# A shorter path to the first row maxima, and the last batch's post-attention work in pieces, in a fused AdaLN, attention and grouped-linear kernel

### What does this kernel compute?

```python
# x [8, 1024, 256] f32; 16 heads of 16; DC = 64; every batch b has its own W1[b], b1[b], W2[b], b2[b]
mod = (silu(c) @ wmod).reshape(8, 6, 1, 256)
sa, ca, ga, sb, cb, gb = (mod[:, i] for i in range(6))
ga = (2 * (ga >= 0) - 1) * maximum(abs(ga), 0.25)      # gb likewise
h = layernorm(x) * (1 + ca) + sa
Q = (h @ W_dq) @ W_uq; c_kv = h @ W_dkv; K = c_kv @ W_uk; V = c_kv @ W_uv
attn = softmax(causal(Q K^T / sqrt(16)))               # per head
x = x + ga * ((attn V) @ W_o)
h = layernorm(x) * (1 + cb) + sb
x = x + gb * ((h @ W1[b].T + b1[b]) @ W2[b].T + b2[b]) # two linear layers, no function between them
```

### What was edited?

At the start, the ones in three rows of `ks` come from a DMA that spreads a small row that VectorE sets, and no longer from a GpSimd memset. `x` of batch 0 is loaded in two halves. The Q and K projections run by halves of the tokens, outermost, and the parts of the first group of heads are stored and loaded by those halves: the loads of the first half wait for its own store, and the other heads' rows are stored after them.

At the end, the sums of batch 7 are inverted and multiplied in as four pieces: groups 0 and 1, group 2, and the two token halves of group 3. The first three go through while the attention still runs; the fourth has a DMA of its own and is multiplied in by VectorE. The inverses are spread into tiles that are free by then, and `xa`, which still holds the batch's input, takes the place of the reloaded residual. The layer norm's moments, its normalisation (on VectorE in the epilogue), the bias, the linear layers and the store of the output are done by halves of the tokens. In the other batches ScalarE normalises as before.

```diff
...
-    UPS = [[("up", t, w, i) for w in range(2) for i in range(QH)] for t in range(2)]
+    UPS = [[("up", t, w, i) for i in range(QH) for w in range(2)] for t in range(2)]
...
-    EPILOGUE = tasks_of("post")
+    HALVES = range(QH)
+    EPILOGUE = W12 + [BIAS] + ATTN_OUT + [task for i in HALVES for task in LN2_T[i * KD:(i + 1) * KD] + FFN[i * QB // 2:(i + 1) * QB // 2]]
...
-    PRODUCER.update({task: LN2_T[-1] for task in FFN})
+    PRODUCER.update({task: LN2_T[task[-1] // (QB // 2) * KD + KD - 1] for task in FFN})
...
         x1 = w1
+        x1_last = xa
+        inv_last = (cqT, hT[:, 1, :])
...
+        piece_rows = ((0, 2 * GH * T), (2 * GH * T, 3 * GH * T), (3 * GH * T, 3 * GH * T + GH * QB), (3 * GH * T, 3 * GH * T + GH * QB))
+        def piece_of(rows_d, p):
+            if p < 2:
+                return rows_d[(0, 2 * GH)[p]:(2 * GH, 3 * GH)[p], :]
+            return rows_d[3 * GH:4 * GH, :].rearrange("h n -> (h n)").rearrange("(i h n) -> i h n", i=QH, h=GH)[p - 2]
...
         def split(eng, ops, a, phase, t):
-            for w in range(2):
-                for i in range(QH):
-                    n = (t * 2 + w) * QH + i
+            for i in range(QH):
+                for w in range(2):
+                    n = (t * QH + i) * 2 + w
...
-            sp.dma_start(xa[:], x_v[:, 0:T]).then_inc(s["x_loaded"], 16)
+            sp.dma_start(xa[:, 0:QB, :], x_v[:, 0:QB]).then_inc(s["x_half_loaded"], 16)
+            sp.dma_start(xa[:, QB:T, :], x_v[:, QB:T]).then_inc(s["x_loaded"], 16)
             sp.dma_start(wmod_s, wmod.rearrange("(k p) n -> p k n", p=P)).then_inc(s["loaded_wmod"], 16)
+            sp.wait_ge(s["ones_row"], 1)
+            sp.dma_start(ks[ROWS:ROWS + 3, :, :], parts[0:3, 0, 0, :].rearrange("p (o n) -> p o n", o=1)
+                         .broadcast_to([3, H, S])).then_inc(s["k_ones"], 16)
...
             def store_parts(a, t):
                 for w in range(2):
-                    sp.wait_ge(s["split_step"], a * 24 + (t * 2 + w + 1) * 6 + 6)
+                    sp.wait_ge(s["split_step"], a * 24 + (t * 4 + 3 + w) * 3 + 6)
                     sp.dma_start(parts_d[w, t].rearrange("g r n -> r g n"), parts[:, w, :, :])\
+                      .then_inc(s["parts_stored"], 16)
+            HR = GH * DK
+            def store_first(i):
+                sp.wait_ge(s["split_step"], (i + 1) * 6 + 6)
+                for w in range(2):
+                    sp.dma_start(parts_d[w, 0, :, 0:HR, i * NQ:(i + 1) * NQ].rearrange("g r n -> r g n"),
+                                 parts[0:HR, w, :, i * NQ:(i + 1) * NQ]).then_inc(first_stored[i], 16)
+            def load_first(i):
+                sp.wait_ge(first_stored[i], 32)
+                for w in range(2):
+                    for block, part in enumerate((Q_PART, K_PART)[w]):
+                        sp.dma_start((qs, ks)[w][block * DK:(block + 1) * DK, 0:GH, i * NQ:(i + 1) * NQ],
+                                     parts_d[w, 0, part, 0:HR, i * NQ:(i + 1) * NQ].rearrange("(h d) n -> d h n", d=DK))\
+                          .then_inc(first_loaded[i], 16)
...
+            def store_second_rows():
+                for w in range(2):
+                    sp.dma_start(parts_d[w, 0, :, HR:P, :].rearrange("g r n -> r g n"), parts[HR:P, w, :, :])\
                       .then_inc(s["parts_stored"], 16)
...
+            def store_half(i):
+                b, g = B - 1, G - 1
+                sp.wait_ge(s["u_taken"], b * G * QH + g * QH + i + 2)
+                cols = slice(i * NQ, (i + 1) * NQ)
+                for j in range(GH):
+                    sp.dma_start(piece_of(sums_d, 2 + i)[j:j + 1, :], us[j * VC + DK:j * VC + DK + 1, g % 2, cols])\
+                      .then_inc(half_sums_stored[i], 16)
+                for j in range(GH):
+                    h = g * GH + j
+                    sp.dma_start(uc[h % HT * DK:(h % HT + 1) * DK, h // HT, cols],
+                                 us[j * VC:j * VC + DK, g % 2, cols]).then_inc(half_u_stored[i], 16)
+            def load_piece(p):
+                b = B - 1
+                if p == 0:
+                    for parity in range(2):
+                        sp.wait_ge(sums_stored[parity], b * H * 8 + GH * 16 + 16)
+                elif p == 1:
+                    sp.wait_ge(sums_stored[0], b * H * 8 + 2 * GH * 16 + 16)
+                else:
+                    sp.wait_ge(half_sums_stored[p - 2], GH * 16)
+                if p == 3:
+                    sp.wait_ge(inv_made[2], 1)
+                a, z = piece_rows[p]
+                sp.dma_start(sums[a:z, :], piece_of(sums_d, p).rearrange("h (c n) -> (h c) n", n=P)).then_inc(sums_in[p], 16)
+            def invert_piece(p):
+                a, z = piece_rows[p]
+                sp.wait_ge(inv_made[p], 1)
+                sp.dma_start(piece_of(inv_d, p).rearrange("h (c n) -> (h c) n", n=P), inv[a:z, :]).then_inc(inv_out[p], 16)
+                sp.wait_ge(inv_out[p], 16)
+                width = S if p < 2 else NQ
+                q0 = NQ if p == 3 else 0
+                h0, nh = ((0, 2 * GH), (0, GH), (GH, GH), (GH, GH))[p]
+                rows = piece_of(inv_d, p).rearrange("h (o n) -> h o n", o=1).broadcast_to([nh, DK, width])
+                sp.dma_start(inv_last[min(p, 1)][h0 * DK:(h0 + nh) * DK, q0:q0 + width], rows).then_inc(inv_in[p], 16)
+            def store_last(i):
+                sp.wait_ge(*taken(epilogue, FFN[(i + 1) * QB // 2 - 1]))
+                sp.dma_start(out_v[:, (B - 1) * T + i * QB:(B - 1) * T + (i + 1) * QB], x1_last[:, i * QB:(i + 1) * QB, :])\
+                  .then_inc(s["out_stored"], 16)
             def load_residual(p, phase):
...
                 store_group(b, 1)
+                if not pre:
+                    load_piece(0)
                 if pre:
                     load_stacks(b + 1, 1)
                     store_parts(b + 1, 1)
                 max_rows(b, 3)
                 load_b1(b, phase, post)
+                if not pre:
+                    invert_piece(0)
                 store_group(b, 2)
+                if not pre:
+                    load_piece(1)
                 if pre:
                     load_stacks(b + 1, 2)
                 if post:
                     store_out(b - 1, phase)
                 load_post(b)
+                if not pre:
+                    store_half(0)
+                    load_piece(2)
+                    invert_piece(1)
+                    invert_piece(2)
                 if pre:
...
-            store_parts(0, 0)
-            load_stacks(0, 0)
+            store_first(0)
+            store_first(1)
+            load_first(0)
+            store_second_rows()
+            load_first(1)
             load_stacks(0, 1)
...
             max_rows(0, 0)
             each_batch(iteration)
-            store_group(B - 1, G - 1)
-            load_sums(B - 1)
-            sp.wait_ge(s["scratch_ready"], epilogue.base)
-            inverses(B - 1)
-            load_residual(B - 1, epilogue)
-            store_out(B - 1, epilogue)
-            sp.wait_ge(s["out_stored"], B * 16 + 16)
+            store_half(1)
+            load_piece(3)
+            invert_piece(3)
+            for i in HALVES:
+                store_last(i)
+            sp.wait_ge(s["out_stored"], B * 16 + 32)
...
+            pool.sem_inc(stack_loaded[0], 192)
...
+            def normalise_piece(p):
+                b = B - 1
+                pool.wait_ge(inv_in[p], 16)
+                if p == 0:
+                    for parity in range(2):
+                        pool.wait_ge(us_stored[parity], b * H * 8 + GH * 16 + 16)
+                elif p == 1:
+                    pool.wait_ge(us_stored[0], b * H * 8 + 2 * GH * 16 + 16)
+                else:
+                    pool.wait_ge(half_u_stored[0], GH * 16)
+                if p > 0:
+                    pool.wait_ge(normed, p)
+                k = min(p, 1)
+                rows = slice(*((0, P), (0, P // 2), (P // 2, P))[p])
+                cols = slice(0, S if p < 2 else NQ)
+                nc.gpsimd.tensor_tensor(uc[rows, k, cols], uc[rows, k, cols], inv_last[k][rows, cols], ALU.mult)\
+                  .then_inc(normed, 1)
+            def rstd_half(i):
+                tiles = slice(i * QB, (i + 1) * QB)
+                pool.wait_ge(half_var[i], 1)
+                if i == 0:
+                    pool.wait_ge(normed, 3)
+                nc.gpsimd.tensor_tensor(rstd[:, 1, tiles], var[:, 1, tiles], half[:, tiles], ALU.pow).then_inc(half_rstd[i], 1)
+            def add_bias_half(i):
+                pool.wait_ge(s["bias_ready"], B)
+                pool.wait_ge(half_xn[i], QB)
+                for t in range(i * QB, (i + 1) * QB):
+                    nc.gpsimd.tensor_tensor(x1_last[:, t, :], x1_last[:, t, :], bias[:], ALU.add).then_inc(half_biased[i], 1)
...
-            pool.wait_ge(ln_rstd[0], 2)
-            nc.gpsimd.memset(ks[ROWS:ROWS + 3, :, :], 1.0).then_inc(s["k_ones"], 1)
-            pool.wait_ge(s["k_ones"], 1)
...
```

(125 more changed lines are left out.)

### Where does the old version spend its time?

The page is one execution under the profiler, slowest core; times in us unless marked ns, Lnnn a source line. Parts: engine busy times, 40 slices in busy tenths (PEclk is TensorE's granted clock), DMA queues, the critical chain, the costliest instruction groups (busy, mean ns, idle before and its releaser), DMA issues.

```text
span 1432.0 us, 24943 instructions
## 1 busy us (share of the span) xinstructions
PE 1312.6 (92%) x8744; PEld 642.3 (45%) x8744; DVE 1019.6 (71%) x3156; ACT 824.7 (58%) x1234; POOL 335.0 (23%) x307
## 2 busy tenths in 40 slices
PE   3589989999999999999999999999999999999946
PEld 2224334444554445444554435544454445544525
DVE  4588768777778778867777767877687778778302
ACT  2217656566547575566557575566666575556721
POOL 5300330125101350026201350015301260010112
PEclk9759989999999999999999999999999999999977
DMA  3772186607762185616763086614765086421240
GB/s 90 132 148 47 48 162 125 114 31 126 153 141 87 49 161 123 145 31 118 139 150 101 31 162 138 128 48 91 140 144 117 18 166 144 108 60 17 84 80 30
DMA packets 99469, 147.75 MB, mean 103 GB/s; under 512 B 17608, under 2 KB 53896, under 8 KB 99344
## 3 DMA queue, kind: packets, MB, share of 16 engines
q1 hardware_dynamic: 99344, 146.15, 47.6%
HBM read 102.31 MB, written 34.62 MB: 96 GB/s over the span
## 4 chain that ended last, share of the span: by engine, by line
PE 69%; DVE 16%; ACT 6%; issue 4%; DMA 3%; POOL 1%; SPq 1%; ACTq 0%; DVEq 0%; POOLq 0%
PE u L1110 15%; PE sm L1077 15%; PE st L1094 12%; DVE sm L807 6%; PE sm L1019 4%; PE sm L1055 4%; PE sm L1040 4%; PE sm L1060 3%; PE st L1092 3%; DVE mx L811 3%; PE sm L1016 2%; ACT xn L680 2%; ACT prob L703 2%; PE sm L1012 2%; PE sm L1023 2%
## 5 line engine op out<-in xcount | busy, mean ns | idle before, releaser
L703 ACT ACTIVATE prob<-st 128x1024 f32<-128x1024 f32 (+3 forms) x768 | 584.8, 811 | 336.6 <-PE st L1094 333.4
L807 DVE CUSTOM_DVE_ANT_0 sm<-sm,mask_qk 128x128 f32<-128x128 f32 (+3 forms) x1024 | 480.7, 513 | 171.5 <-PE sm L1077 166.7
L1077 PE MATMUL sm<-ks,qs 96*128 96x512 bf16 (+3 forms) x1536 | 451.9, 338 | 32.3 <-DMA ks<-parts_scratch 13.2
L1094 PE MATMUL st<-qs,ks 99*128 99x512 bf16 (+3 forms) x1536 | 408.4, 328 | 1.8 <-ACT prob L703 1.1
L811 DVE TENSOR_REDUCE mx<-sm 128x1 f32<-128x512 f32 x512 | 333.4, 685 | 55.2 <-PE sm L1077 52.7
L1110 PE MATMUL u<-prob,vs 128*32 128x512 f32 (+3 forms) x3072 | 328.7, 501 | 8.7 <-ACT us L691 8.3
L1077 PEld LDWEIGHTS sm<-ks,qs 96*128 96x128 bf16 x1536 | 139.7, 98 | 301.0 <-issue 86.8
L1092 PE MATMUL st<-mask_kq,ident_b 128*128 128x128 bf16 x1024 | 205.6, 221 | 14.0 <-DMA qs<-mrow 8.4
L1094 PEld LDWEIGHTS st<-qs,ks 99*128 99x128 bf16 x1536 | 148.4, 99 | 121.2 <-ACT prob L703 20.2
L580 POOL TENSOR_TENSOR rstd<-var,half 128x8 f32<-128x8 f32 x16 | 26.3, 1643 | 618.8 <-DVE var L792 618.8
L807 DVE DVE_READ_ACCUMULATOR2_ANT mx<- 128x1 f32 x1024 | 142.4, 139 | 0.1
(11 more groups left out here) (124 smaller groups left out, 1040.8 us busy)
## 6 DMA issues: line engine op xcount, KB each, us to landing
parts_scratch<-parts SPq DMA_DIRECT2D x32, 768.0 KB, 6.5
qs<-parts_scratch SPq DMA_DIRECT2D x192, 128.0 KB, 4.7
ks<-parts_scratch SPq DMA_DIRECT2D x192, 128.0 KB, 7.2
w<-L_ffn_W_dram SPq DMA_DIRECT2D x16, 1024.0 KB, 5.4
xa<-L_attn_x_dram SPq DMA_DIRECT2D x8, 1024.0 KB, 5.7
uc<-us SPq DMA_DIRECT2D x128, 64.0 KB, 2.4
w<-L_attn_x_dram SPq DMA_DIRECT2D x8, 1024.0 KB, 6.2
w<-inv_scratch SPq DMA_DIRECT2D x16, 512.0 KB
```

The costliest lines, as they stand in the source:

```text
L703: nc.scalar.activation(prob[:, n % 2, 2 * pair:2 * pair + 2, q0:NQ], st[:, pair, :, q0:NQ], ACT.Exp, scale=SCALE).then_inc(s["exped"], 1)
L807: last = nc.vector.tensor_tensor_reduce(out=scores, in0=scores, in1=mask_qk[:, NQ - w:NQ], scale=1.0, scalar=LOWEST, op0=ALU.add, op1=ALU. ...
L1077: last = mm(bank[:, j * w:(j + 1) * w], qs[0:ROWS, h, qb * P:(qb + 1) * P], ks[0:ROWS, h, k0:k0 + w], start=True, stop=True)
L1094: last = mm(st[:, pair, j, q0:NQ], ks[:, h, kb * P:(kb + 1) * P], qs[:, h, qh * NQ + q0:(qh + 1) * NQ], start=not diagonal, stop=True, ski ...
```

### How fast was the old version?

| | us |
|---|---|
| median of three runs | 1432.26 |
| profiled execution, its own time | 1433.82 |
| span of its trace | 1432.0 |
| TensorE busy | 1312.6 (92%) |
| VectorE busy | 1019.6 (71%) |
| ScalarE busy | 824.7 (58%) |
| GpSimd busy | 335.0 (23%) |
| last of the eight normalisations of the prologue (L680) begins at | 17.9 |
| first max tile begins at | 63.01 |
| last attention matmul of batch 7 ends at | 1369.10 |
| end of the bias matmuls in the epilogue | 1376.54 |

### What did the forecast say?

The middle, bound by TensorE, hardly changes; the chain of waits at the two ends shortens, by about 14 us at the start and 26 us at the end: 1432.3 - 14 - 26 = 1392 us, range 1384 to 1404 us.

### What happened to the run time?

New time over old: 0.9727, so faster.

The changed kernel took 1393.86 us (median of four runs, 1391.74 to 1395.64) beside 1433.11 us of the kernel before; the ratio is 0.9727, 95% interval 0.9707 to 0.9746. The forecast was 1392 us, 1384 to 1404 us.

A forecast was written before the change was run, and what follows sets the result against it.

The forecast's parts named there:

- The small instruction at the start: Start: VectorE's 11.41 us instruction on 16 columns, held up by GpSimd's 13.7 us memset, should take under 1 us.
- What would bound the start then: Start: modulated transposes wait for ScalarE normalisations, ending near 18.5 instead of 28.5 us; 10 us saved, less about 1.
- The first group in halves: Start, first group's store and load: first half's store hidden, half the bytes to land; about 5 us less, max tiles as before.
- The pieces of the inverse: End: only an eighth left behind the attention, done at 1383 us; projection begins near 1377 instead of 1396.11 us.
- The clock in the projection: End: the cold first 16 matmuls take 3.5 us instead of 6.06 us, since TensorE hardly pauses.
- The halves behind the projection: End: first half's layer norm hides behind second half's projection; linear layers, 9.18 us, cut in two, about 2 us in waits.
- The way to the other side: Both ends: new DMAs delay last batch, clock falls, start's stall moves; costing 40 us, about 1436 us; chance slower 0.01.

The follow-up runs named there:

- start alone: The changed kernel with all of its end undone, finishing the last batch as in the kernel before: 1421.25 us, ratio to before 0.9915.

### Why was the prediction right?

The kernel is 39 us faster because work that nothing could hide at its two ends was shortened: 13.3 us ahead of the first score matmul and 25.2 us behind the last attention matmul, with 1271.0 and 1270.8 us between them. The largest single cause is the inverse of the softmax sums of the last batch. With it done at once again the kernel took 1411.06 us instead of 1393.86 us, and its tail behind the attention 54.4 us instead of 37.7 us. The forecast had 14 us at the start and 26 us at the end, so both sums held. That they held so closely is in part luck: two steps inside the first missed in opposite directions, and in the second a miss of 3 us was made up elsewhere.

**The small instruction at the start: right.** I held that an 11.41 us VectorE instruction on 16 columns only waited for a GpSimd memset of 13.7 us. It takes 0.18 us without the memset. With the memset alone put back, which began 2.1 us earlier than before the change, it took 9.59 us and ended with it at 26.2 us, and the kernel took 1403.03 us, 9.2 us more. These stalls agree with the Trainium skill, "SBUF — State Buffer", section "Who interferes with whom": VectorE in a mode that uses both ports and GpSimd exclude each other for a whole instruction, and `tensor_scalar`, which this is, can be in such a mode. Which mode it was in no run here shows.

**What would bound the start then: the time right, the link wrong.** I said the modulated transposes would wait for ScalarE's normalisations until 18.5 us, and put 1 us on top for the longer queue of loads. (The normalisations had ended at 18.5 us before the change too; 28.5 us was when the transposed tiles could be modulated.) They now ended at 16.3 us, since the statistics of `x` began 2.3 us sooner; the last weights landed at 17.54 us and were the link. The first projection matmul began 8.6 us earlier, against 9 us in the sum.

**A term that was missing.** The eight projection matmuls behind the stall had taken 6.43 us at up to 1.22 us each; without the long pause they take 3.72 us. That is 2.7 us that the sum did not have. With the memset back they took 5.56 us.

**The first group in halves: right up to the maxima, then partly given back.** I priced it at 5 us and said that the max tiles behind would run as before. The first max tile gained 6.9 us beyond the 11.3 us that the split had gained, and the complete maxima 5.2 us, as priced. But the attention gained only 2.0 us of that. This is the step that failed: I let the attention follow the maxima as before, and left out what their small DMA finds in the queue. Ahead of it stand the loads of the third group's stacks, whose last one came 6.4 us forward (it landed at 84.1 us instead of 90.6 us), while the maxima came 16.4 us forward. Before, these loads had landed 3.6 us ahead of the issue of the maxima's DMA; now seven of the twelve were still under way at the issue, and it landed behind the last of them, 5.8 to 6.6 us after its issue instead of 1.9 us. With the first group stored and loaded whole it landed in 1.9 us again, and the kernel took 1395.46 us, 1.6 us more only, with intervals that overlap. The missing 2.7 us and the 3.2 us given back nearly cancel, and so 14 us became 13.3 us: that is luck.

**The pieces of the inverse: right.** Three of the four pieces go through while the attention runs; the fourth, one token half of one group of heads, is left behind it. I had its product 14 us behind the attention, and it ended 15.1 us behind it. For this piece the spread is 3.50 us instead of 12.55 us and the product 0.70 us on VectorE instead of 4.65 us on GpSimd. The projection, which began 27.0 us behind the attention, begins 7.4 us behind it with its first half and 15.3 us with its second.

**The clock in the projection: wrong.** I held that TensorE would hardly pause. It paused 4.2 us for the fourth piece, and in the second half's 16 matmuls its granted clock was 0.54, so nearly all of them ran at the lower of its two levels, 1.2 GHz; they took 6.73 us instead of the 3.6 us of the first half: 3.1 us. In four other kernels with the pieces and a pause of 4.2 to 4.6 us these matmuls took 5.2 to 5.4 us, at 0.68 to 0.71. The linear layers and transposes behind them ran at the full clock (1.00, against 0.73 from the end of the projection on before the change), which made up for part of that: I had the last addition 32 us behind the attention and it ended 34.3 us behind it, and the store behind it took less than the 5 us I had left for it (3.4 us from the addition's end to the end of the span).

**The halves behind the projection: right in kind.** With the transposes and linear layers of both halves in one piece each, the stretch behind the projection grew by 3.0 us, and the kernel took 1396.25 us. That is 3.0 us of the 8.5 us that are left of the end's 25.2 us when the inverse is done at once. The traces show two more things in these 8.5 us, and they overlap with it: TensorE is busy for 3.6 us less behind the projection (9.5 us instead of 13.07 us), at a granted clock of 1.00 instead of 0.73, and from the last addition to the end of the span it is 3.4 us instead of 4.9 us, where the last store is of 512 tokens instead of 1,024. No run takes these apart, nor what the layer norm of the first half is worth beside the projection of the second.

**The way to the other side did not come.** I had named, as the strongest case against, that the new DMAs of the last batch hold up its slots. They did not: the last batch took 140.1 us before and after. (That case would have had to cost 44 us to give the 1436 us that I put beside it, and not 40 us.)

That the second group's rows are stored late is not what delays the maxima's DMA. With those rows stored ahead of the first loads GpSimd's split began 6.2 us sooner, but the last of the third group's stack loads landed at 84.25 us instead of 84.12 us, the maxima right behind it, and attention began at 84.9 us instead of 84.8 us. What stays open is what the attention would gain if the maxima's DMA were issued ahead of those stack loads; no run tries it.

### What carries over to other kernels?

When a kernel is bound by one engine in its middle, follow the chain of waits through its first and last 60 us. What all of the last batch's output hangs on, here the inverse of its sums, can be done for all but the last eighth while the main loop still runs; this was worth 16.7 us here. When a very short instruction takes many microseconds and ends together with one of another engine, try whether that one holds it up: here it was worth 9.2 us. And when one path is brought forward, ask which transfers are in the queue ahead of the small DMA that ends it: it now landed behind them (6.2 us instead of 1.9 us).

### What did the runs show of the hardware?

- A GpSimd memset of 3 partitions by 16,384 bf16 took 13.7 us, and it held up a VectorE `tensor_scalar` of 128 by 16 for 11.4 and 9.6 us. The same rows filled by a DMA from a row of 3 by 1,024, which VectorE sets in 0.91 us, stood nowhere on the chain.
- A DMA of 8 KB landed 1.9 us after its issue when the loads issued ahead of it on the same queue had landed. With 5 to 7 loads of 128 KB ahead of it still under way, the first of three such DMAs landed 0.1 to 0.2 us behind the last of those loads, in six kernels; that was 4.3 to 6.6 us after its issue.
- TensorE was busy without a break from 1355.6 to 1366.6 us at a granted clock of 1.00, then paused for 4.2 us; in the 6.7 us behind the pause the clock was 0.54.
- The unchanged middle, from the first score to the last attention matmul, took between 1267.8 us (first group whole) and 1274.4 us (start alone) in the single traces. In stretches of 20 us behind 220 us, three were at a granted clock of 0.91 or below in the first, seven below 1.00 in the second, and five after the change (1270.8 us). But the kernel with the inverses at once had three too and took 1271.6 us, so the clock's dips may be only part of it. A difference of 2 us between such kernels is better read from the stretches that the change touches than from the whole span.
